# A two-layer decoder: the output put together in 13 tiles of 128 tokens, rows cleared ahead, and the column scores placed differently in a step

## The diff under test

- `xs` is cleared as a whole, in 64 pieces of 442 KB copied from a block of zeros: 32 during the self-attention, 32 during the first expert stage. `fill_tails` is gone.
- `tile_rows` has one tile to a partition instead of all tiles on one, and turns the two columns of results into rows with two matmuls on PE.
- `UNITS`: no unit in the first place of a step, two in each of the last two places.
- In the first expert stage the second half of the down projection comes behind the transposes of the next tile, and two steps of ACT and DVE change places.
- In the second expert stage the x tiles are loaded 8 ahead instead of 4, and the weights are released earlier in SP's order. Slots and combining weights (100 partitions by 16 sequences) are stored to DRAM token by token and loaded again as 128 partitions by 13, in elements of 4 bytes.
- The final stage works on 13 tiles of 128 tokens instead of 16 of 100.
- The biases `bd` of the second expert stage are stored in step 12 of the self-attention instead of at its end.

```diff
@@ -53,6 +53,8 @@
 CAP = SEQS * ROWS + P
+TOKENS = SEQS * ROWS
+TOKEN_TILES = (TOKENS + P - 1) // P
 SPARE = E1 * CAP
...
@@ -175,6 +177,17 @@
         return [self.landed]
+PIECES = 2 * FFN0_TILES
+def zero_pieces(xs):
+    rows = SPARE // PIECES
+    pieces = xs[0:SPARE].rearrange("(n b c r) d -> n b c (r d)", n=PIECES, c=2, r=8)
+    zeros = xs[SPARE:SPARE + 16].rearrange("(c r) d -> c (r d)", r=8).unsqueeze(0).to_broadcast([rows // 16, 2, 8 * D])
+    return pieces, zeros
 def self_attention(nc, dram, x_in, x_out, xs, bd, lead):
...
@@ -246,8 +259,11 @@
+    CLEAR = {1: range(0, 4), 2: range(4, 7), 3: range(7, 10), 12: range(26, 29), 13: range(29, 32)}
...
@@ -270,6 +286,11 @@
                     sp.dma_start(x[at.slot(4)][:, :], x_in[i + 4]).then_inc(x_landed[at.slot(4)], 16)
+                if isinstance(i, int) and i == 12:
+                    sp.wait_ge(fb_lo_done, 1)
+                    for k, t in enumerate((fb_hi, fb_lo)):
+                        for n in range(2):
+                            sp.dma_start(bd[n, k], t[n * E1:(n + 1) * E1, :].bitcast(F32)).then_inc(fb_out, 16)
                 if isinstance(i, int) and i == 13:
...
@@ -302,15 +323,18 @@
                     sp.dma_start(xs_spare, zeros[:, :].unsqueeze(1).to_broadcast([ZERO_ROWS, P // ZERO_ROWS, D])).then_inc(cleared, 16)
+                if isinstance(i, int) and i in CLEAR:
+                    sp.wait_ge(cleared, 16)
+                    for n in CLEAR[i]:
+                        sp.dma_start(xs_piece[n], xs_zeros).then_inc(cleared_rows, 16)
+                if not isinstance(i, int):
+                    for n in (2, 3):
+                        sp.dma_start(xs_piece[i * 2 + n], xs_zeros).then_inc(cleared_rows, 16)
             pipeline(sp, SEQS, 4, 2, 4, body, ring=4)
...
                 sp.wait_ge(stored[par], landed(SEQS // 2 - 1))
-            sp.wait_ge(fb_lo_done, 1)
-            for k, t in enumerate((fb_hi, fb_lo)):
-                for n in range(2):
-                    sp.dma_start(bd[n, k], t[n * E1:(n + 1) * E1, :].bitcast(F32)).then_inc(fb_out, 16)
             sp.wait_ge(fb_out, 64)
-            sp.wait_ge(cleared, 16)
+            sp.wait_ge(cleared_rows, 16 * PIECES // 2)
         @block.gpsimd
...
@@ -928,7 +952,7 @@
     GROUPS, PACK, ONES, QUAD, NU, PARTS = lead.GROUPS, lead.PACK, lead.ONES, lead.QUAD, lead.NU, lead.PARTS
-    UNITS = ((0, 1), (2,), (3, 4), (5,), (6, 7), (8,), (9, 10), (11,))
+    UNITS = ((), (0, 1), (2,), (3, 4), (5,), (6, 7), (8, 9), (10, 11))
     both, ring = (0, 1), range(4)
...
@@ -1033,12 +1058,10 @@
             pipeline(sp, SEQS, 4, 2, SEQS - 4, body, ring=4, begin=-1)
-            tables.fill_tails(sp, xs, 0)
             for k in ring:
...
                 sp.wait_ge(sent[k], 32 * (SEQS // 4))
-            tables.wait_filled(sp)
         @block.gpsimd
...
@@ -1239,6 +1261,7 @@
             tables.count(pe, ps_o[0:ROWS, 0:E])
+            tables.turn(pe, ps_o)
         @block.scalar
...
@@ -1485,72 +1503,52 @@
         pe.matmul(ps, self.ones[:, :], self.routes.so_far[SEQS % 2][:, :], start=True, stop=True).then_inc(self.counted, 1)
-    def part(self, n):
-        unit = self.routes.experts // 8
-        return range(unit * sum(self.SHARE[:n]), unit * sum(self.SHARE[:n + 1]))
-    def fill_tails(self, eng, xs, n):
-        E = self.routes.experts
-        eng.wait_ge(self.tails_done, 1)
-        for e in self.part(n):
-            row = eng.value_load(self.routes.tail[0:1, e:e + 1], min_val=0, max_val=E * CAP - P)
-            eng.dma_start(xs[bass.ds(row, P), :].rearrange("(a r) d -> a (r d)", a=16), xs[SPARE:SPARE + P, :].rearrange("(a r) d -> a (r d)", a=16)).then_inc(self.filled[n], 16)
...
+    def turn(self, pe, ps):
+        T = self.routes.tiles
+        pe.wait_ge(self.step, self.STEPS)
+        for n in range(2):
+            done = pe.matmul(ps[0:1, n * T:(n + 1) * T], self.col[:, n:n + 1], self.ident[0:T, 0:T], start=True, stop=True)
+        done.then_inc(self.turned, 1)
+    STEPS = 10
+    def tile_rows(self, dve, ps):
+        E, T, r = self.routes.experts, self.routes.tiles, self.routes
+        steps = [0]
+        def then(ins):
+            steps[0] += 1
+            ins.then_inc(self.step, 1)
+            dve.wait_ge(self.step, steps[0])
+        endf, begin, base, past, inside, within, at, row = (t[:, :] for t in (self.endf, self.begin, self.base, self.past, self.inside, self.within, self.at, self.row))
+        def col(n):
+            return self.col[:, n:n + 1]
+        tile = self.column[0:T, 0:1]
+        dve.wait_ge(self.one_set, 1)
         dve.wait_ge(self.counted, 1)
...
-    def tile_rows(self, dve):
...
+        then(dve.tensor_scalar(self.nt[:, :], ps[0:ROWS, 0:E], float(P - 1), None, ALU.add))
         then(dve.tensor_scalar(self.nt2[:, :], self.nt[:, :], P.bit_length() - 1, None, ALU.logical_shift_right))
...
         then(dve.tensor_copy(r.ntf[:, :], self.nt2[:, :]))
...
-        dve.tensor_tensor(self.past, by_tile(self.endf[:, :]), by_expert(one[:, 0:T]), ALU.is_le)
...
-        then(dve.tensor_tensor(self.inside, self.inside, self.past, ALU.subtract))
...
-        then(dve.tensor_tensor(self.at, self.inside, self.at, ALU.mult))
...
+        then(dve.tensor_tensor_scan(endf, self.one[:, :], r.ntf[0:T, :], 0.0, ALU.mult, ALU.add))
+        dve.tensor_copy(r.end[0:1, :], self.endf[0:1, :])
+        dve.tensor_scalar(past, endf, tile, None, ALU.is_le)
+        then(dve.tensor_tensor(begin, endf, r.ntf[0:T, :], ALU.subtract))
+        dve.tensor_scalar(within, begin, tile, None, ALU.is_le)
+        dve.tensor_reduce(col(2), past, AX.X, ALU.add)
+        then(dve.tensor_scalar(base, begin, tile, -float(P), ALU.subtract, ALU.mult))
+        dve.tensor_tensor(inside, within, past, ALU.subtract)
+        dve.tensor_scalar(col(1), col(2), float(E - 1), None, ALU.min)
+        then(dve.tensor_tensor(at, base, r.room[0:T, :], ALU.add))
+        dve.tensor_reduce(col(3), inside, AX.X, ALU.add)
+        then(dve.tensor_tensor(row, inside, at, ALU.mult))
+        dve.tensor_scalar(col(4), col(3), -float(SPARE), float(SPARE), ALU.mult, ALU.add)
+        then(dve.tensor_reduce(col(5), row, AX.X, ALU.add))
+        then(dve.tensor_tensor(col(0), col(5), col(4), ALU.add))
+        dve.wait_ge(self.turned, 1)
+        dve.tensor_copy(r.row[0:1, :], ps[0:1, 0:T])
+        dve.tensor_copy(r.expert[0:1, :], ps[0:1, T:2 * T]).then_inc(self.done, 1)
 class ChoiceTables:
...
@@ -1598,8 +1597,27 @@
         for k in (0, 1):
-            dve.tensor_tensor(self.routes.weight[:, k, :], self.sc[:, k, :], self.rs[:, :], ALU.mult)
+            dve.tensor_tensor(self.routes.weight[:, k, :], self.sc[:, k, :], self.rs[:, :], ALU.mult).then_inc(self.weighed, 1)
         self.steps = n[0]
+    STEPS = 19
+    def store_by_token(self, eng, slots, weights):
+        r = self.routes
+        eng.wait_ge(self.step, self.STEPS)
+        eng.wait_ge(self.weighed, 2)
+        for k in (0, 1):
+            eng.dma_start(slots[k].rearrange("(b r) -> r b", r=ROWS), r.slot[:, k, :], allow_slow_non_contiguous=True).then_inc(self.token_out, 16)
+            eng.dma_start(weights[k].rearrange("(b r) -> r b", r=ROWS), r.weight[:, k, :], allow_slow_non_contiguous=True).then_inc(self.token_out, 16)
+    def load_by_token(self, eng, slots, weights):
+        r, full = self.routes, TOKENS // P
+        eng.wait_ge(self.token_out, 64)
+        for k in (0, 1):
+            for to, by in ((r.token_slot, slots), (r.token_weight, weights)):
+                eng.dma_start(to[:, k, 0:full], by[k][0:full * P].rearrange("(t p) -> p t", p=P), allow_slow_non_contiguous=True).then_inc(self.token_in, 16)
+                eng.dma_start(to[0:TOKENS - full * P, k, full:], by[k][full * P:].unsqueeze(1), allow_slow_non_contiguous=True).then_inc(self.token_in, 16)
     def result_rows(self, dve):
...
@@ -1764,9 +1783,12 @@
                     sp.dma_start(ys[i - 1], y[at.slot(-1)][:, :]).then_inc(stored[at.slot(-1)], 16)
+                if at.on(0):
+                    sp.dma_start(xs_piece[i + PIECES // 2], xs_zeros).then_inc(s["cleared"], 16)
             pipeline(sp, routes.tiles, 2, 1, 2, body)
...
                 sp.wait_ge(stored[k], landed(routes.tiles // 2 - 1))
+            sp.wait_ge(s["cleared"], 16 * (PIECES // 2))
         @block.gpsimd
...
@@ -1812,6 +1834,14 @@
                 done.then_inc(hT_ps[k], 1)
+            def down_half(k, i, at):
+                need(pe, hT_sb[k], i + 1)
+                for q in range(k * FC // 2, (k + 1) * FC // 2):
+                    pe.matmul(ps_y[:, :].rearrange("p (n d) -> p n d", n=2), hT[0][:, q, :], down[:, at, :, q, :], start=q == 0, stop=False)
+                    done = pe.matmul(ps_y[:, 0:D], hT[1][:, q, :], down[:, at, 0, q, :], start=False, stop=q == FC - 1)
+                return done
             def body(i, half, par, pre, main, post):
...
@@ -1826,13 +1856,7 @@
                     need(pe, s["y_sb"], i - 1)
-                    for k in both:
```

(113 more changed lines are left out.)

77 lines of the change are left out of this document (26 added, 51 removed).

## The program it belongs to

```python
x = norm(x + L0_attn(x))                    # causal self-attention, 16 heads
x = norm(x + L0_xattn(x, ctx, ctx))         # 361 keys, 16 heads of 16
x = norm(x + L0_ffn(x))                     # 8 experts, top 2: relu(x Wg) * (x Wu), then Wd, 1024 wide
x = norm(x + L1_attn(x))                    # gated linear recurrence
x = norm(x + L1_xattn(x, ctx, ctx, mask))
x = norm(x + L1_ffn(x))                     # 16 experts, top 2: gelu(norm(x W1 + b1)) W2 + b2
```

## Where the time went without the edit

| | us |
|---|---|
| time before, median of 3 runs (1560.6 to 1562.6) | 1561.17 |
| the profiled execution's own time | 1562.95 |
| its span | 1561.3 |
| PE busy | 1292.6 (83%) |
| DVE busy | 937.4 (60%) |
| POOL busy | 822.4 (53%) |
| ACT busy | 615.3 (39%) |

### One profiled run, no edit

The page is one execution under the profiler, slowest core; times in us unless marked ns, Lnnn a source line. Parts: engine busy times, 40 slices in busy tenths (PEclk is TensorE's granted clock), DMA queues, the critical chain, the costliest instruction groups (busy, mean ns, idle before and its releaser), DMA issues. The chain is left out here.

```text
span 1561.3 us, 37267 instructions
## 1 busy us (share of the span) xinstructions
PE 1292.6 (83%) x11474; PEld 1099.0 (70%) x11475; DVE 937.4 (60%) x3080; ACT 615.3 (39%) x1397; POOL 822.4 (53%) x860
## 2 busy tenths in 40 slices
PE   6999969999989369999999688689998997279930
PEld 5888847888878258878788577679887887156610
DVE  2777746777767463333334378657887995433336
ACT  1444525545434212222222189534444443134510
POOL 1522447777764264686660169666777763211156
PEclk8999989999998579999999889889999999589965
DMA  3100147666673360222200142376676661642223
GB/s 112 40 23 18 31 127 201 170 172 189 178 192 94 100 254 28 107 104 107 104 27 27 31 133 72 97 208 183 175 193 168 176 163 33 213 157 84 87 86 103
DMA packets 122630, 186.14 MB, mean 119 GB/s; under 512 B 36814, under 2 KB 107646, under 8 KB 119934
## 3 DMA queue, kind: packets, MB, share of 16 engines
q1 hardware_dynamic: 102154, 105.41, 23.8%
q10 hardware_dynamic: 10856, 42.71, 10.1%
q0 software_dynamic: 9488, 36.35, 6.8%
HBM read 129.72 MB, written 57.80 MB: 120 GB/s over the span
## 5 line engine op out<-in xcount | busy, mean ns | idle before, releaser
L1261 ACT ACTIVATE xa_m_pT<-xa_m_ps_t 121x400 f32<-121x400 f32 (+1 forms) x384 | 180.6, 504 | 194.5 <-PE xa_m_ps_t L1142 190.4
L1142 PE MATMUL xa_m_ps_t<-xa_qs,xa_ks 112*121 112x200 f32 (+1 forms) x768 | 155.9, 309 | 11.1 <-POOL xa_qs L1070 9.0
L1123 PE MATMUL xa_m_ps_s<-xa_ks,xa_qs 96*100 96x362 f32 x512 | 136.2, 348 | 33.5 <-PEq L155 20.9
L1070 POOL TENSOR_TENSOR xa_qs<-xa_m_nzT,xa_w_pick 16x800 fp32r<-16x800 f32 x64 | 99.1, 1549 | 103.6 <-ACT xa_m_nzT L1249 73.3
L1303 DVE TENSOR_REDUCE xa_m_nmx<-xa_m_ps_s 100x2 f32<-100x722 f32 x128 | 115.0, 905 | 49.7 <-PE xa_m_ps_s L1123 48.5
L1142 PEld LDWEIGHTS xa_m_ps_t<-xa_qs,xa_ks 112*121 112x121 f32 (+1 forms) x768 | 128.0, 188 | 23.0 <-issue 7.5
L1311 DVE CUSTOM_DVE_ANT_0 xa_m_junk<-xa_m_ps_s,xa_mb 100x361 bf16<-100x361 f32 x256 | 125.5, 529 | 8.2 <-issue 8.0
L1885 DVE TENSOR_TENSOR ff_h<-ff_ps_u,ff_rg 128x512 f32<-128x512 f32 x64 | 44.3, 692 | 118.0 <-PE ff_ps_u L1803 74.6
L1108 POOL DMA_INDIRECT xs<-xa_m_xo,r_slot x64 | 65.9, 1030 | 72.5 <-DVE r_slot L1406 62.7
L1833 PE MATMUL ff_ps_y<-w_split,ff_hT_hi 128*128 x256 | 98.2, 416 | 7.0 <-DVE ff_hT_lo L1889 5.2
L1123 PEld LDWEIGHTS xa_m_ps_s<-xa_ks,xa_qs 96*100 96x100 f32 x512 | 73.0, 170 | 35.8 <-issue 34.5
(11 more groups left out here) (334 smaller groups left out, 3814.2 us busy)
## 6 DMA issues: line engine op xcount, KB each, us to landing
xa_ks<-kd ACTq DMA_DIRECT2D x180, 181.0 KB, 3.7
kd<-xa_kp SPq DMA_DIRECT2D x64, 362.0 KB, 3.8
w_raw<-in_ff_w POOLq DMA_DIRECT2D x4, 3072.0 KB, 10.4
xa_ctx<-in_ctxT SPq DMA_DIRECT2D x32, 361.0 KB, 4.5
xa_qs<-qd SPq DMA_DIRECT2D x192, 50.0 KB, 2.3
ff_x<-xs SPq DMA_DIRECT2D x72, 128.0 KB, 2.0
w_first<-in_ff_w POOLq DMA_DIRECT2D x3, 3072.0 KB, 10.4
ys<-ff_y SPq DMA_DIRECT2D x72, 128.0 KB, 1.7
```

Of the source, the lines that this page charges most:

```text
L1070: pool.tensor_tensor(qs[k][rows, h, :, :, :].rearrange("p r g n -> p (r g) n"), nzT[h][rows, :].unsqueeze(1).to_broadcast([ONES, 8, ROWS]) ...
L1123: done = pe.matmul(ps_s[0:ROWS, 2 * (p % 2) + r, 0:KEYS_EVEN], qs[at.slot(1)][0:PACK, p // 4, r, p % 4, :], ks[k][0:PACK, p, :], start=Tru ...
L1142: done = pe.matmul(ps_t[0:kn, u % 2, g * 2 * ROWS:(g + 1) * 2 * ROWS], ks[k][0:PACK + ONES, 2 * t + g, k0:k0 + kn], qs[at.slot(0)][0:PACK ...
L1261: act.activation(pT[at.slot(0, 2)][0:kn, 4 * t:4 * t + 4, c, :], ps_t[0:kn, u % 2, 0:QUAD].rearrange("p (h n) -> p h n", h=4), ACT.Exp).th ...
```

## On the chip

Faster: a run takes 1.8% less time than it did.

| | before | after |
|---|---|---|
| time, median of 4 runs on one chip, us | 1561.88 (1560.6 to 1563.4) | 1533.88 (1531.87 to 1536.11) |
| ratio | | 0.9821, 95% interval 0.9804 to 0.9838 |
| the profiled execution's own time, us | 1562.95 | 1533.53 |
| its span, us | 1561.3 | 1531.4 |

What follows compares the result with a forecast made beforehand. PE was taken to set the pace inside the cross-attentions, with gains where PE stands still. The terms -7 - 3.5 - 3 - 4 - 9.5 + 10 sum to -17 us, so 1544 us, range 1528 to 1559.

Steps and rivals of the forecast that it cites:

- Column scores between the places of a step: Both cross-attentions: PE sets the pace and its sum stays, so moving column scores counts 0, with 4 us either way.
- The ends of the cross-attentions: With clearing done beforehand and quicker tables only the scatter's landing remains: about 7 us less in the second, 3.5 in the first.
- Reordering and the earlier bias store: Reordering the first expert stage and storing the biases earlier: 4 us less together, by estimate.
- The x tile in the second expert stage: PE's 8.96 us wait: the tile will be there, but weights arrive only shortly before, so 3 us come back.
- The tables in elements of 4 bytes: Reload of 6400 elements at the second expert stage's end, unhidden: up to 23 us at 0.058 each, counted as 10 more.
- strongest way to a slower kernel: Tables' store and reload at full 0.058 us hold back result stores, about 20 us each; gathers grow: 1570 us; slower 0.07.
- The final stage: Paced by POOL's two gathers, 3.25 us a sequence; if issue time hardly grows with rows, three passes less give 9.5 us.

## Review

### Why the prediction held, and where it missed

The forecast was 1544 us (1528 to 1559), 17 us less than before; the kernel took 1533.88 us, 28.0 less than the 1561.88 beside it. The time fell inside the range, but the sum holds two large errors of opposite sign: by the stages of the two traces the gains were under-counted by some 26 us and the loss by 13. That the time came out inside the range is in part luck.

**The main cause.** The gain is many stretches taken out in which PE stood still, some of the final stage, where it has no work, among them; in the first expert stage most of it lies inside what the profile counts as PE's busy time. The largest pieces by the stages of the two traces: the final stage -11.8 us, the ends of the two cross-attentions -11.5, the inside of the first cross-attention -10.7, the first expert stage -7.9, the self-attention -4.4. A store of 6400 elements of 4 bytes holds up the second expert stage, which takes 15.8 us more. With that store alone written in runs of 64 bytes the kernel took 1516.93 us, ratio 0.9704 to the kernel before instead of 0.9821: 17 to 19 us are lost there.

**Column scores between the places of a step: counted as 0, within 4; here the prediction failed.** It took PE for the limit, from 25 us of the second cross-attention in which PE was busy for 23.96, and carried this over to the first. There PE was busy for 23.42 of 25 us, and over eight steps (140 us) it stood still for 10.1. It waited for POOL's spread of the maximum of the second half of the heads, 5.2 us in these steps: unit 6 of the scores by columns, in the fifth place, came before POOL was done. That PE's busy sum stays as it is was right (129.9 and 129.7 us); that therefore nothing moves was not. One place later the wait is gone: the step fell from 17.5 to 16.7 us. The old placing put back alone made the changed kernel 1542.9 us; the new placing alone made the old kernel 1551.64 us beside 1560.64. So it is worth 9 us. In the second cross-attention 0 was right to about 1 us (313.4 and 314.7 us), though not because nothing happened: PE's waits for DVE's value evictions grew from 1.9 to 4.8 us in four steps.

**The ends of the cross-attentions: -7 and -3.5 forecast, -7.6 and -3.9 measured.** This step was right. With clearing and tables as of old in the otherwise changed kernel the ends of the second and the first took 15.4 and 12.1 us instead of 8.4 each. Yet that kernel as a whole was only 2 to 4 us slower than the change (1538.19 us beside 1560.64), so what the clearing ahead is worth in total isn't settled: 2 to 4 us by the times of the two kernels, 10.7 by the two ends.

**Reordering and the earlier bias store: -4 together by estimate, -12.3 measured.** Two terms without a row behind them. The first expert stage got 7.9 us shorter; with the old order put back there alone it took 350.8 us again, where before it took 350.6, and the kernel 1540.02 us. PE waited 15 times for DVE's low half of the transposed activations, 5.2 us in all; now each tile takes 9.46 us instead of 9.88, and of the 13 us that this brings, 5 return as longer waits for weights. The bias store, no longer behind the last step of the self-attention, accounts for the 4.4 us there as far as the traces go: in the kernel before with nothing changed but the placing that stage took 225.2 us, and in the changed kernel 221.2, or 221.5 with nothing cleared ahead. In the kernel before, SP issued the last results of the stage at 218.1 us, the biases from 220.0 to 222.0, and the next stage began at 225.6; in the changed kernel these results went out at 217.9 and the next stage began at 221.2. No run moved this store alone.

**The x tile in the second expert stage: -3 forecast, -7 measured.** The forecast had the x tile in time but the weights only shortly before. In the changed kernel the gap of the results in which the wait lay fell from 14.0 to 7.02 us, so 7 us came back. With the store of the tables in runs of 64 bytes the stage took 146.8 us, 3.8 of them the reload, so 143 without it where it was 149.8. In the kernel without the tables the stage fell from 149.8 to 146.5 us only, since the first result came 2.7 us later after the stage's start than in the kernel before; no run shows why.

**The tables in elements of 4 bytes: +10 forecast, +23.1 measured, and in another place.** The term took 0.058 us, the average of all packets of the queue, for 6400 elements loaded at the stage's end, and cut it to 10 us in the view that tiny packets are cheaper; the store it put at nothing. For the elements loaded the view was right, and more than that: they took 0.009 us each, 3.5 us over 16 engines, and the stage's end got 3.8 us longer. For the store it was wrong: written in runs of 64 bytes instead, the same bytes took so much less time of the engines that each element of 4 bytes comes to 0.070 us. 6400 of these over 16 engines are 28 us, and from the first store's issue at 1352.75 to ACT's next result at 1382.64 it took 29.9. The next result's store, issued behind them at 1372.67, had landed then, and ACT had waited 19.7 us for its buffer: 19.3 us on the path. The prediction had this mechanism, result stores held back in the same queue, only in its strongest way to a slower kernel, at about 20 us. The Trainium skill, page "DMA: Bandwidth & Descriptors", section "Rules for kernel authors", says that a strided last dimension is lowered to one descriptor for each element, and advises to rearrange it; the traces agree, with 6000 packets less on the queue once the store was contiguous. The Trainium skill, the same page, section "Specifications", gives 512 bytes as the smallest transfer at line rate, with a read-modify-write below it; the traces agree with the low rate (24 GB/s at a DMA share of 1.00), and no run here shows the read-modify-write. The runs of 64 bytes lie below that size too, and with them no result store was held back.

**The final stage: -9.5 forecast, -11.8 measured.** Three passes less was right, and so was that a gather's issue doesn't grow with its rows; it even fell, from 1.06 and 1.00 us for the two gathers to 1.00 and 0.95, and a pass takes 3.03 us instead of 3.25. But the final stage and the tables are one bargain: the changed kernel without both, with 16 passes again, took 1521.01 us, ratio 0.9734. The tiles of 128 tokens as they are cost 13 us net by the medians, and 7 us by the two stages that they touch (19.1 us lost, 12.0 gained). Whether they would pay with a layout that is stored in longer runs and still comes back by token wasn't tried: the kernel timed with the store in runs combines other rows.

### What to carry to other kernels

Read the busy share of every stage that an edit touches, not of the one that is easiest to find: a shared line of code may take out a wait in one stage and add one in the next. Before moving a result through DRAM to change its layout, count the elements of the last dimension that isn't contiguous, price those stored and those loaded apart from a trace (here 0.07 us and 0.009 us each), and ask what else stands in the same DMA engines just then; the cost appears as a wait of an engine that has nothing to do with the table. A stage that ends with DMAs behind the last compute pays for them there (the two ends were 10.7 us longer with the clearing in them); whether the whole kernel gains as much has to be measured too, as here it was 2 to 4 us.

### What the runs showed of the hardware that was not expected

- An element of 4 bytes stored to DRAM wasn't cheaper than the average packet: 0.070 us (0.066 to 0.074) against 0.058 us for the average of the same queue before the change, over packets of some 1 KB. It didn't start like that: from 1354.1 to 1354.9 us, near the store's beginning, an element took 0.009 us, from 1356 to 1372 us 0.078.
- An element of 4 bytes loaded from DRAM took 0.009 us of an engine throughout. The 6400 elements loaded cost 3.8 us on the path against 19.3 for those stored. SP needed 5.4 us to issue the eight DMAs of the reload, 1471.17 to 1476.6.
- The issue of a DMA grew while the engines were full: SP needed 0.35 us for the first of the four stores, then 1.38, 2.46 and 7.78 us, and 6.37 us for the x tile behind them. With the stores in runs of 64 bytes these five took 0.35, 0.31, 0.34, 0.34 and 0.37 us.
- POOL's indirect gather of 128 rows took no longer to issue (0.95 to 1.00 us) than that of 100 rows (1.00 to 1.06 us).
- A PE that is busy for 39.43 of 40 us can still give 3% more: 204 and then 211 matmuls in the same time at the same granted clock of 1.00, after one reordering in the first expert stage.
